# The products w*B of two neighbouring tiles as one VectorE instruction over two PSUM banks

### Which function is being tuned?

```python
dA = jnp.exp(delta[..., None] * A)
dBu = delta[..., None] * Bm[:, :, None, :] * u[..., None]
def step(h, xs):
    dA_t, dBu_t, C_t = xs
    h = dA_t * h + dBu_t
    y = jnp.einsum('bdn,bn->bd', h, C_t)
    return (h, y)
...
out = (y + u * D) * jax.nn.silu(z) @ out_proj_w      # then the residual and the experts
```

### What does the change do?

One VectorE instruction now makes the products of tiles k and k + 1 (k even). The two banks of `dbu` become one tensor of two banks; `w_ps` is read twice by a broadcast. The instruction waits until all scans before tile k are done, and each scan waits until the instruction with both products is done. The small matmul and the copies in the opening that used `dbu[0]` only take the new name.

```diff
-        dbu = [bank("dbu0"), bank("dbu1")]
+        dbu = ctx.enter_context(nc.psum_tensor("dbu", [P, 2, C], F32))
...
-            def mul(f, k):
+            def mul_pair(f, k):
                 gr, j = divmod(k, J)
                 if j == 0:
                     dve.wait_ge(wrep_ready, G * f + gr + 1)
                 if k == 0:
                     dve.wait_ge(bcrep_landed, 64 * f + 64)
                 if not isinstance(f, int) or K * f + k >= 2:
-                    dve.wait_ge(scan_done, K * f + k - 1)
-                v.tensor_tensor(dbu[k % 2][:, :], w_ps[gr % 2][:, :],
-                                bc_rep[:, at(f % 2, 1), j, :].rearrange("p o t -> p (o t)"),
-                                ALU.mult).then_inc(mul_done, 1)
+                    dve.wait_ge(scan_done, K * f + k)
+                v.tensor_tensor(dbu[:, :, :], w_ps[gr % 2][:, :].unsqueeze(1).broadcast_to([P, 2, C]),
+                                bc_rep[:, at(f % 2, 1), j:j + 2, :].rearrange("p o j t -> p (o j) t"),
+                                ALU.mult).then_inc(mul_done, 2)
 
             def scan(f, k):
                 gr, j = divmod(k, J)
                 dve.wait_ge(exp_done, K * f + k + 1)
-                dve.wait_ge(mul_done, K * f + k + 1)
+                dve.wait_ge(mul_done, K * f + k - k % 2 + 2)
...
-                v.tensor_tensor_scan(h[:, k % H_RING, :], da[:, k % DA_RING, :], dbu[k % 2][:, :],
+                v.tensor_tensor_scan(h[:, k % H_RING, :], da[:, k % DA_RING, :], dbu[:, k % 2, :],
                                      carry[:, at(slot(f), 1), k], ALU.mult, ALU.add).then_inc(scan_done, 1)
...
-                    mul(f, k)
-                    mul(f, k + 1)
+                    mul_pair(f, k)
                     scan(f, k)
                     scan(f, k + 1)
```

More of the change, by code:

```diff
@@ L478, in _ @@
                 for st in range(S):
-                    src = dbu[0][DG * st:DG * st + DG, N * gr:N * gr + N].rearrange("p (j s) -> p j s", s=S)
+                    src = dbu[DG * st:DG * st + DG, 0, N * gr:N * gr + N].rearrange("p (j s) -> p j s", s=S)
                     last = v.tensor_copy(a_rep[DG * st:DG * st + DG, gr, :], src[:, :, st])
@@ L803, in _ @@
             for gr in range(G):
-                last = t.matmul(dbu[0][:, N * gr:N * gr + N], spread[:, gr % Q, :], a_neg[:, gr // Q, :], start=True, stop=True)
+                last = t.matmul(dbu[:, 0, N * gr:N * gr + N], spread[:, gr % Q, :], a_neg[:, gr // Q, :], start=True, stop=True)
             last.then_inc(arep_mm, 1)
```

### Where does the old version spend its time?

One profiled execution on the slowest core, in us unless ns is written; L12 is line 12 of the kernel. 1 busy time (PEld: TensorE's weight loads), 2 busy tenths in 40 slices (PEclk: granted clock), 3 DMA queues, 4 the chain that ended last, 5 costly groups with the idle time before them and its releaser, 6 DMA issues. The chain is left out here.

```text
span 726.2 us, 9367 instructions
## 1 busy us (share of the span) xinstructions
PE 495.9 (68%) x2095; PEld 238.9 (33%) x2095; DVE 618.8 (85%) x1015; ACT 384.5 (53%) x674; POOL 493.1 (68%) x460
## 2 busy tenths in 40 slices
PE   0775758785784777588667857657885633888874
PEld 0332212231231223122222311222352222888864
DVE  3369999999999999999999999999999474555553
ACT  1369845664684567468556736754543100555542
POOL 5503795788679668867966886796767363477774
PEclk9997988998998899798989989796899755899997
DMA  6084422604312250442225047322602088878760
GB/s 171 4 155 107 90 64 56 117 9 103 88 35 58 61 116 5 102 87 42 54 65 116 1 104 187 59 53 64 232 0 100 22 299 222 307 261 297 287 226 19
DMA packets 45964, 80.69 MB, mean 111 GB/s; under 512 B 9005, under 2 KB 18545, under 8 KB 45680
## 3 DMA queue, kind: packets, MB, share of 16 engines
q1 hardware_dynamic: 41408, 74.67, 38.6%
q0 software_dynamic: 2496, 4.76, 2.5%
q10 hardware_dynamic: 2032, 0.95, 0.6%
HBM read 31.46 MB, written 9.45 MB: 56 GB/s over the span
## 5 line engine op out<-in xcount | busy, mean ns | idle before, releaser
L351 POOL TENSOR_TENSOR h<-h,bc_rep 128x512 f32<-128x512 f32 x256 | 330.8, 1323 | 10.7 <-POOL carry L342 2.9
L455 DVE TENSOR_TENSOR_SCAN h<-da,carry,dbu 128x512 f32<-128x512 f32 x256 | 312.2, 1259 | 0.6 <-PE y_ps L779 0.6
L623 ACT ACTIVATE da<-delta_rep,a_rep 128x512 f32<-128x512 f32 x256 | 177.9, 718 | 140.1 <-DVE h L455 139.9
L760 PE MATMUL w_ps<-w,spread 128*128 (+1 forms) x128 | 85.6, 756 | 123.6 <-DVE dbu L443 123.5
L443 DVE TENSOR_TENSOR dbu<-w_ps,bc_rep 128x512 f32<-128x512 f32 x256 | 162.8, 680 | 0.0
L779 PE MATMUL y_ps<-h,gather 128*32 128x512 f32 x512 | 124.5, 631 | 0.0
L342 POOL COPY carry<-h 128x4 f32 (+1 forms) x64 | 18.0, 281 | 137.2 <-DVE h L455 137.2
L760 PEld LDWEIGHTS w_ps<-w,spread 128*128 128x128 f32 x128 | 22.1, 215 | 165.4 <-issue 88.5
L779 PEld LDWEIGHTS y_ps<-h,gather 128*32 128x32 f32 x512 | 32.4, 121 | 98.6 <-issue 98.6
L724 PE MATMUL pa<-xn_t,w_tap 128*128 (+1 forms) x128 | 61.7, 629 | 1.0 <-ACT xn_t L547 1.0
L1129 POOL DMA_INDIRECT out<-done_rows,id_out x39 | 39.6, 1015 | 20.9 <-DVE done_rows L1277 11.4
(11 more groups left out here) (190 smaller groups left out, 615.4 us busy)
## 6 DMA issues: line engine op xcount, KB each, us to landing
now<-record SPq DMA_DIRECT2D x39, 579.0 KB, 4.0
bc_rep<-bc_scratch SPq DMA_DIRECT2D x32, 512.0 KB, 10.4
delta_rep<-delta SPq DMA_DIRECT2D x256, 64.0 KB, 2.0
record<-w_turned SPq DMA_DIRECT2D x2, 2048.0 KB, 11.2
x_rows<-x_ext SPq DMA_DIRECT2D x4, 532.0 KB, 8.6
x_ext<-in_L_attn_x SPq DMA_DIRECT2D x4, 512.0 KB, 9.8
xn_t<-in_L_ffn_W SPq DMA_DIRECT2D x1, 2048.0 KB, 9.5
w_turned<-xn_t SPq DMA_DIRECT2D x1, 2048.0 KB, 14.1
```

The costliest lines, as they stand in the source:

```text
L351: g.tensor_tensor(hk, hk, c_rep, ALU.mult).then_inc(hc_done, 1)
L455: v.tensor_tensor_scan(h[:, k % H_RING, :], da[:, k % DA_RING, :], dbu[k % 2][:, :], carry[:, at(slot(f), 1), k], ALU.mult, ALU.add).then_ ...
L623: a.activation(da[:, k % DA_RING, :], delta_rep[:, gr, :], ACT.Exp, scale=a_rep[:, gr, j:j + 1]).then_inc(exp_done, 1)
L760: t.matmul(w_ps[gr % 2][:, :], spread[:, q, :], w[:, at(f % 2, 1), half, :].rearrange("p o t -> p (o t)"), start=True, stop=True).then_inc ...
```

### How long did it take before?

| | |
|---|---|
| time, median of 3 runs | 732.43 us |
| span of the profiled execution | 726.2 us |
| VectorE (DVE) busy | 618.8 us, 85% |
| GpSimd (POOL) busy | 493.1 us, 68% |
| TensorE (PE) busy | 495.9 us, 68% |
| ScalarE (ACT) busy | 384.5 us, 53% |
| scans (L455), 256 | 312.2 us |
| products w*B (L443), 256 | 162.8 us |

### What did the forecast say?

VectorE was taken to bound the kernel; 9.0 us from product to scan and 8.8 us from scan to product made 17.8 us, plus 1 us for waits behind the blocked one: 751 us, range 744 to 757 us.

### Did it help?

Run time went up by 5.0%.

The changed kernel takes 768.29 us (767.13 to 769.89, 4 runs) against 732.32 us (731.14 to 733.0, 4 runs) of the kernel before, measured on the same chip: the ratio is 1.0504, with a 95% interval of 1.0482 to 1.0525. The prediction was 751 us with a range of 744 to 757 us: the right direction, half the size.

The account below looks back on a forecast made before the run.

Parts of the forecast that it names:

- VectorE as the limit: VectorE, busy practically every moment from 57 to 560 us: each microsecond on it is one at the end.
- The double product at 1.23 us: Each round's merged multiplication on VectorE: taken to last 1.23 us.
- The rival: Double multiplication runs 1.15 us start to start, waits released without a gap: 128 times 0.03 us saved, about 728.5 us; faster 0.06.
- The price of a wait on the neighbour: VectorE rounds: a dependent instruction starts 0.02 us after its neighbour's end, an independent one 0.08 us before; together 17.8 us.
- the 9.0 us that I had summed: Double multiplication to its scan: 1.25 us against 1.18 us, 0.07 us more in 128 rounds.
- 1 us for this in all: Allowance of 1 us for waits standing behind the blocked one at a group's start.
- 0.10 us in 88: Last scan to next double multiplication: 0.10 us later in 88 rounds without gate, SiLU or delta instruction between, 8.8 us.

### Why the direction was right and the size was not

**The main cause.** The change made each scan round wait twice for the instruction just ahead of it on VectorE, the engine that sets the pace, and that alone is the slowdown. With narrow products as before and only the two waits tightened, the kernel took 778.13 us against 731.68 us, and the change itself 768.29 us. With the scan's wait tightened alone it took 759.40 us. So the scan's wait on the product costs 27.7 us and the product's wait on the scan about 18.7 us. The changed kernel is 9.8 us below the one with both waits and narrow products: about 4 us of that is the double width's own gain in the rounds, and 5.3 us are neighbouring instructions that happened to take less time.

**VectorE as the limit: right.** The prediction said that every microsecond on VectorE is one at the end, since it had no idle time from 57 to 560 us. The stretch from the first product to the end of the scans grew by 38.7 us in the profile, and the time by 36.0 us; what follows the scans stayed as it was (166.2 and 165.0 us).

**The double product at 1.23 us: right.** It measured 1,230 ns on average, where two narrow ones took 1.27 us together. The rival, a double product that starts its successor after 1.15 us and is released without a gap (728.5 us), didn't happen: a waiting scan never started before the product's end.

**The price of a wait on the neighbour: this step failed.** I took 0.02 us after the end, from a pair of SBUF instructions in the opening of the kernel, and so 0.07 us per round for the scan (9.0 us) and 0.10 us for the product (8.8 us). The two stretches, from product to scan and from scan to product, grew by 26.4 and 21.0 us. In the compiled program the instructions of the opening carry their one wait themselves; in the rounds of the changed kernel neither the first scan nor the product carries the wait that blocks, and in the loop register and address work stands behind it too. What the sequencer (the part of the engine that hands out its instructions) still has to do after a blocked wait is no longer hidden by a running instruction:

- In unrolled chunks the scan mostly started 0.10 to 0.11 us after the product's end, since behind the wait for the product came the scan itself with its wait for the exponentials. With the same two waits written in the other order, so that the scan carried the blocked one, it started 0.04 us after it, and the kernel with its loop written out went from 757.97 to 749.87 us. There the stretch from product to scan is 10.1 us longer than in the kernel before, near the 9.0 us that I had summed.
- In the loop, register and address instructions stand there too. The scan started 1.36 to 1.72 us after its product's start, where unrolled chunks have 1.31 to 1.34 us. I had allowed 1 us for this in all; writing the loop out took 10.3 us off (768.29 to 757.97 us).
- From scan to product, 0.19 us or more were lost in 93 rounds, where I had 0.10 us in 88. A double product with one wait alone started 0.10 us after the scan's end, a narrow one in its place 0.03 us after it, though the two narrow ones then take 1.30 us instead of 1.27 us. The compiled programs show the difference: the double product carries no wait anywhere, and its one wait stands in an instruction in front of it; the narrow one carries it. Where the narrow one carried the wait for `w_ps` instead, and the wait for the scan stood in front, it too started only 0.11 us after the scan's end. No run made the double product carry its wait.

By the Trainium skill, *Perfetto Trace Analysis*, section "DVE / Act Engine Instruction", an instruction is pushed into a wait queue, which it leaves for the engine once its semaphores are satisfied, while the sequencer decodes the next. That agrees with the scan that starts 0.04 us after the end when it carries the blocked wait itself. The Trainium skill, *VectorE: DVE Perf Modes*, section "The DRAIN you can't avoid", has a chain of eight copies that takes 13.88 us with or without a semaphore after each. That doesn't carry over here: tightening two waits cost 46 us.

**What was not foreseen and went the other way.** The gates, SiLU and delta instructions took 8.7 us less in the changed kernel (48.2 to 39.5 us), with no edit to them. Without this the time would have been near 777 us, by adding the 8.7 us. At least 7.4 us of it are in the three kinds with two SBUF inputs (`delta<-delta,ln`, `u<-zg,u`, `w<-delta,u`); the gates and the other SiLU instructions, which read one input from PSUM, stayed at 0.65 to 0.69 us. The partner is GpSimd. In the opening, where it does nothing beside them, the three kinds took 1.22 to 1.23 us in every kernel. In the rounds it depends on who starts first. `w<-delta,u` in the same chunk, in the kernel before, in the changed kernel, and with narrow products and the two waits tightened, each with the products of GpSimd beside it:

```profile
297.40 1.26 POOL L351 TENSOR_TENSOR h<-h,bc_rep 128x512 f32<-128x512 f32 x1
298.23 1.51 DVE L424 TENSOR_TENSOR w<-delta,u 128x1024 f32 x1
298.62 2.25 POOL L351 TENSOR_TENSOR h<-h,bc_rep 128x512 f32<-128x512 f32 x1
...
320.41 1.20 DVE L424 TENSOR_TENSOR w<-delta,u 128x1024 f32 x1
320.45 2.29 POOL L351 TENSOR_TENSOR h<-h,bc_rep 128x512 f32<-128x512 f32 x1
...
320.85 1.27 POOL L351 TENSOR_TENSOR h<-h,bc_rep 128x512 f32<-128x512 f32 x1
320.88 2.32 DVE L424 TENSOR_TENSOR w<-delta,u 128x1024 f32 x1
```

The one that starts second takes longer by about what the first still has to run: VectorE 2.32 us when GpSimd's 1.27 us product had begun 0.03 us earlier, 1.51 us when 0.43 us of it were left, and 1.20 us when GpSimd came second and took 2.29 us itself. The rounds had moved against GpSimd, and the gain was luck. The Trainium skill, *Advanced Engine Details and Errata*, section "GPSIMD Details", says that GpSimd shares a read and a write interface with VectorE and conflicts with its instructions that have two SBUF inputs. The rows agree: when the product went to SBUF and the scans had two SBUF inputs, they took 1,735 ns instead of 1,267 ns on average.

### What carries over to other kernels?

On an engine that is never idle, look at each instruction's wait before merging two: a wait that reaches one instruction further back was free here, while in the changed kernel a wait on the neighbour cost 0.13 to 0.54 us from start to start, more than the 0.04 us by which one double product is shorter than two narrow ones (1.23 and 1.27 us). If such a wait can't be avoided, put another instruction between (a gate there took the loss to zero), write the wait that blocks first, look in the compiled program whether the instruction then carries it (the double product and the scans in the loop didn't), and keep register and address work out from behind it; writing the loop out and reordering the waits was worth 18 of 36 us. Price a dependence by rows of the same kind of instruction with the same waits and in the same loop, not by a clean pair from the opening.

### What did the runs show of the hardware?

- The order in which satisfied and blocking waits are written changes the time: 1.33 us from product to scan against 1.27 us with the same waits, 8.1 us over the kernel.
- Inside a hardware loop a blocked wait was followed by up to 0.48 us before the instruction started, at the place with the most waits and register work; the same place took 0.10 us with the loop written out.
- Whether an instruction carries the blocked wait itself shows in its start: 0.03 or 0.04 us after the end of the one that it waits for, against 0.10 to 0.11 us where the wait stands in an instruction in front of it.
- The same multiplication `w<-delta,u` of 128x1024 took 1,201, 1,505 or 2,317 ns on average in kernels that differ only in waits and in the width of another instruction, by where a GpSimd product of 1.27 us stood beside it.
